# Sixteen bf16 products ahead of a query stage, and a bias scaled one stage earlier

## The chip, the cores and the metric

One core of one Trainium2 chip (eight cores) runs the whole program. The metric is the device time of one execution in microseconds. TensorE is PE in the profile, VectorE is DVE, ScalarE is ACT, GpSimd is POOL and SyncE is SP. TensorE's clock has two levels here, 1.2 and 2.4 GHz, which the profile gives as a granted share of 0.50 and 1.00.

## The reference, cut to what matters

Two layers act on x of 2048 tokens by 128 features. Each normalizes x, scales and shifts it by a modulation, runs an attention part and then an expert part. The change lies in the first layer's second part, a mixture of attention experts. Every token picks the best two of eight query experts, and all tokens share keys and values:

```python
gates = _topk_gates(x @ gate_w, KA)                                  # KA = 2 of EA = 8
q = (jnp.einsum('bsd,edh->bseh', x, q_w) + q_b) * HD ** (-0.5)      # HD = 128
k = x @ k_w + k_b
v = x @ v_w + v_b
scores = jnp.einsum('bqeh,bkh->beqk', q, k)
rel_s = jnp.einsum('bqeh,rh->beqr', q, rel_table)
```

What follows adds a relative-position bias to the scores, takes softmax, applies the values, and sums the two chosen experts' outputs by their gates.

## The kernel before, in words

Activations lie transposed, features on 128 partitions and tokens along 2048 columns, in four blocks of 512. The program is a chain of stages. Each stage is a function that opens one block, in which every engine runs its own list of instructions in order and meets the others through semaphores; at a block's end all engines meet at a barrier. So a stage begins only when the one before it has ended on every engine, and TensorE has no product across a barrier.

The stages around the change, in order:

- `top2_gates` finds for each token the two experts. It leaves, in bf16 and 32 rows by 2048 columns (`rows_bf`), a one-hot row for each expert and each of the two choices.
- `moa_keys` (L850) makes keys and values. For each block TensorE makes one fp32 key product of 128x512 (L864) and four value products of 128x128 (L868), ScalarE adds the key bias (L875), and VectorE adds the value bias (L883) and writes two shifted copies of the keys (L885, L886).
- A block of its own (L1627 to L1630) in which VectorE scales the query bias: one instruction on 128x8 values.
- `moa_queries` (L889) makes the queries of both choices. It runs 32 units, four blocks by eight experts. In a unit TensorE makes the expert's query of all 512 tokens, one fp32 product (L906; the profile shows an fp32 product as two matmuls), and then two mask products in bf16 (L909), which spread a one-hot row of `rows_bf` over all 128 partitions. ScalarE scales the query and adds the bias (L917). VectorE writes it into `queries` where the mask is set, once for each choice: by a multiplication for the first expert (L928), by a predicated copy for the others (L931). Query and mask products go to PSUM banks by turns: two banks `q_ps`, four banks `mask_ps`, of which a unit takes two. From the third unit on TensorE waits for ScalarE's copy and VectorE's picks of two units before.
- `moa_near_bias` (L938) makes 32 products of queries with the bias table (fp32, 128x256, L961). ScalarE copies each out (L971), and after every four copies SyncE stores them to memory (L986) and loads them back along a diagonal (L982).
- `moa_attention` and then `moa_out` (L1143), the routed-output stage. `moa_out` has 32 units too, each with two mask products from `rows_bf` (L1163, as in the query stage) and one fp32 product of 128x512 (L1172); its VectorE work is one multiplication (L1184) and one predicated copy (L1186) in each unit.

No table or planner orders anything here: each engine's order is the order of the code.

Of the kernel before, what the change touches and what calls it, by code (L numbers as in the profile page):

```python
# [16 lines left out]
ALU = mybir.AluOpType  # L17
# [365 lines left out]
D = P  # L383
# [463 lines left out]
EA = 8  # L847


def moa_keys(nc, tag, c, src, k_w, k_bias, v_w, v_bias, rel, keys, values):  # L850


    with ExitStack() as ctx:
        sem = c.semaphores.of(tag)
        k_ps = ctx.enter_context(nc.psum_tensor(tag + "k_ps", [P, 2, QB], F32))
        v_ps = ctx.enter_context(nc.psum_tensor(tag + "v_ps", [P, 2, QB], F32))
        s_k = sem("k_ready"); s_copy = sem("k_copied"); s_v = sem("v_ready"); s_vcopy = sem("v_copied"); s_side = sem("sides_ready")
        block = ctx.enter_context(nc.Block())

        @block.tensor  # L860
        def _(pe):
            for b in range(NB):
                if b >= 2: pe.wait_ge(s_copy, b - 1)
                pe.matmul(k_ps[:, b % 2, :], k_w, src[:, b * QB:(b + 1) * QB], start=True, stop=True).then_inc(s_k, 1)  # L864
                if b >= 2: pe.wait_ge(s_vcopy, b - 1)
                for k in range(4):
                    t = 4 * b + k
                    mm = pe.matmul(v_ps[:, b % 2, k * D:(k + 1) * D], src[:, t * P:(t + 1) * P], v_w, start=True, stop=True)  # L868
                mm.then_inc(s_v, 1)

        @block.scalar
        def _(act):
            for b in range(NB):
                act.wait_ge(s_k, b + 1)
                act.activation(keys[:, 1, b * QB:(b + 1) * QB], k_ps[:, b % 2, :], ACT.Identity, bias=k_bias).then_inc(s_copy, 1)  # L875

        @block.vector
        def _(dve):
            for b in range(NB):
                cols = slice(b * QB, (b + 1) * QB)  # L880
                dve.wait_ge(s_copy, b + 1)
                dve.wait_ge(s_v, b + 1)
                dve.tensor_tensor(values[:, 4 * b:4 * b + 4, :], v_ps[:, b % 2, :].rearrange("p (t d) -> p t d", t=4),  # L883
                                  v_bias[:, :].unsqueeze(1).to_broadcast([P, 4, D]), ALU.add).then_inc(s_vcopy, 1)
                dve.tensor_scalar(keys[:, 0, cols], keys[:, 1, cols], rel[:, 0:1], None, ALU.add)  # L885
                dve.tensor_scalar(keys[:, 2, cols], keys[:, 1, cols], rel[:, 2 * P - 1:2 * P], None, ALU.add).then_inc(s_side, 1)  # L886


def moa_queries(nc, tag, c, src, q_w, q_bias, rows_bf, queries):  # L889

    with ExitStack() as ctx:
        sb = lambda n, s: ctx.enter_context(nc.sbuf_tensor(tag + n, s, F32))
        sem = c.semaphores.of(tag)
        all_q = sb("all_q", [P, 2, QB])
        q_ps = ctx.enter_context(nc.psum_tensor(tag + "q_ps", [P, 2, QB], F32))
        mask_ps = ctx.enter_context(nc.psum_tensor(tag + "mask_ps", [P, 4, QB], F32))
        s_q = sem("q_ready"); s_copy = sem("q_copied"); s_mask = sem("masks_ready"); s_pick = sem("picked")
        units = [(b, e) for b in range(NB) for e in range(EA)]
        block = ctx.enter_context(nc.Block())

        @block.tensor
        def _(pe):
            for i, (b, e) in enumerate(units):
                cols = slice(b * QB, (b + 1) * QB)
                if i >= 2: pe.wait_ge(s_copy, i - 1)
                pe.matmul(q_ps[:, i % 2, :], q_w[:, e, :], src[:, cols], start=True, stop=True).then_inc(s_q, 1)  # L906
                if i >= 2: pe.wait_ge(s_pick, 2 * (i - 1))
                for k in range(2):
                    mm = pe.matmul(mask_ps[:, i % 2 * 2 + k, :], c.pick_bf[0:32, EA * (1 + k) + e, :], rows_bf[:, cols], start=True, stop=True)  # L909
                mm.then_inc(s_mask, 1)  # L910

        @block.scalar
        def _(act):
            for i, (b, e) in enumerate(units):
                act.wait_ge(s_q, i + 1)
                if i >= 2: act.wait_ge(s_pick, 2 * (i - 1))
                act.activation(all_q[:, i % 2, :], q_ps[:, i % 2, :], ACT.Identity, scale=float(D) ** -0.5, bias=q_bias(e)).then_inc(s_copy, 1)  # L917

        @block.vector
        def _(dve):  # L920
            for i, (b, e) in enumerate(units):
                cols = slice(b * QB, (b + 1) * QB)
                dve.wait_ge(s_copy, i + 1)
                dve.wait_ge(s_mask, i + 1)
                for k in range(2):
                    if e == 0:

                        dve.tensor_tensor(queries[:, k, cols], all_q[:, i % 2, :], mask_ps[:, i % 2 * 2 + k, :], ALU.mult).then_inc(s_pick, 1)  # L928
                    else:
                        if k == 0: dve.wait_ge(s_pick, 2 * i)  # L930
                        dve.copy_predicated(queries[:, k, cols], mask_ps[:, i % 2 * 2 + k, :].bitcast(U32), all_q[:, i % 2, :]).then_inc(s_pick, 1)  # L931
# [504 lines left out]
def vector_columns():  # L1436
    at, n = {}, 0
    for name in VECTORS:
        at[name] = n
        n += WIDTHS.get(name, 1)  # L1440
    return at, n
# [68 lines left out]
def adaln_kernel(nc, ins, out):  # L1510

    at, n_vec = vector_columns()
    with ExitStack() as ctx:
        sb = lambda n, s, d=F32: ctx.enter_context(nc.sbuf_tensor(n, s, d))
        dram = lambda n, s, d=F32: nc.dram_tensor(n, s, d, kind="Internal").ap()
        x = sb("x", [P, S])
        vectors = sb("vectors", [P, n_vec])
        consts = sb("consts", [P, sum(w for _, w in CONST_F32)])
        consts_bf = sb("consts_bf", [P, sum(w for _, w in CONST_BF16)], BF16)
        w_mod = sb("w_mod", [P, 2, 6 * D])  # L1520
        w_qkv = sb("w_qkv", [P, 2, 3 * D])
# [11 lines left out]
        c = Constants(consts, consts_bf, Semaphores(nc))  # L1533

        def vec(name, k=0): return vectors[:, at[name] + k:at[name] + k + 1]
        def mod(layer, i): return modulations[:, layer, i:i + 1]

        def start_loads(sp, loads, signal):
            for dst, src in loads: sp.dma_start(dst, src).then_inc(signal, 16)
# [8 lines left out]
        with nc.Block() as block:  # L1548
            @block.sync
            def _(sp):  # L1550
                start_loads(sp, first, s_load)
                start_loads(sp, later, s_later)
                sp.wait_ge(s_load, 16 * len(first))
# [27 lines left out]
        with ExitStack() as own:  # L1581
            t = lambda n: own.enter_context(nc.sbuf_tensor(n, [P, S], F32))
            h, normed, attended = t("h0"), t("normed0"), t("attended0")
# [9 lines left out]
        with ExitStack() as own:  # L1593
            t = lambda n, s=[P, S], d=F32: own.enter_context(nc.sbuf_tensor(n, s, d))
            h, normed = t("h1"), t("normed1")
            rows = t("moa_rows", [32, S]); rows_bf = t("moa_rows_bf", [32, S], BF16); moe_rows = t("moe_rows", [48, S]); moe_rows_bf = t("moe_rows_bf", [48, S], BF16)
            moe_w1 = t("moe_w1", [P, 8, P]); moe_w2 = t("moe_w2", [P, 8, D]); moe_b2 = t("moe_b2", [48, D]); moe_gate = t("moe_gate", [P, 16])
            with ExitStack() as inner:
# [4 lines left out]
                keys = u("keys", [P, 3, S]); values = u("values", [P, NT, D]); queries = u("queries", [P, 2, S])  # L1603
# [18 lines left out]
                layer_norms(nc, "ln3_", c, [(x, h, mod(0, 4), mod(0, 3)), (h, normed, vec("ln1_w"), vec("ln1_b"))])  # L1622
                await_loads(s_w, loads)
                top2_gates(nc, "g1_", c, normed, gate_w[:, :], EA, rows, rows_bf, token_gates=token_gates)
                moa_keys(nc, "keys_", c, normed, kv_w[:, 0, :], vec("k_b"), kv_w[:, 1, :], v_bias, rel, keys, values)
                scaled_q_bias = u("scaled_q_bias", [P, EA])
                with nc.Block() as block:  # L1627
                    @block.vector
                    def _(dve):
                        dve.tensor_scalar(scaled_q_bias[:, :], vectors[:, at["q_b"]:at["q_b"] + EA], float(D) ** -0.5, None, ALU.mult)  # L1630
                moa_queries(nc, "queries_", c, normed, q_w, lambda e: scaled_q_bias[:, e:e + 1], rows_bf, queries)
                with ExitStack() as deep:
                    near = deep.enter_context(nc.sbuf_tensor("near", [P, 2 * NT, WINDOW], F32))
# [95 lines left out]
```

## Time and profile before

| what | value |
|---|---|
| time of the kernel before, median of 3 runs | 2414.3 us |
| lowest and highest of the runs | 2374.29 and 2422.13 us |
| profiled execution, from its first to its last instruction | 2408.5 us |
| TensorE, matmuls busy | 2102.1 us, 87% |
| VectorE busy | 1418.1 us, 59% |
| ScalarE busy | 1063.9 us, 44% |
| mean granted share of TensorE's clock | 0.906 |

The profile is of one execution. Its span goes from the first instruction to the last; what the timed runs have around the span is not listed for it. Busy time is the union of an engine's instructions in a stretch. Matmuls are pipelined and their ends are modelled, so that one matmul's row can reach into the next one's. "Idle before" names how long an engine stood ahead of an instruction and who let it go; PEq is TensorE's own sequencer, here a barrier. An "L" with a number is a line of the kernel before.

### The profile page before, as it was taken

The page shows a single profiled execution, that of the slowest core. Times are in us where ns is not written, and L with a number is a line of the kernel's source. Part 1 is how long each engine was busy: PE and PEld are TensorE (multiplying, and loading weights), DVE is VectorE, ACT ScalarE, POOL GpSimd, SP SyncE. Part 2 cuts the span into 40 slices and gives each one's busy share as a digit, 9 for nine tenths or more (in the row PEclk, how much of TensorE's full clock was granted, in tenths as well). Part 3 has the DMA queues.
Part 4 walks back from the last instruction along what each step waited for, and adds up shares of the span by engine and source line. Part 5 has one row for each costly group of instructions (what it writes and reads, how often), then busy time and mean ns, then how long its engine had stood idle before and what let it go on. Part 6 is the DMA issues. An engine that isn't in the chain of part 4 may idle for free. (4 is left out here: it accounts for less than half of the span.)

```text
span 2408.5 us, 34150 instructions
## 1 busy us (share of the span) xinstructions
PE 2102.1 (87%) x10606; PEld 1028.7 (43%) x10716; DVE 1418.1 (59%) x2936; ACT 1063.9 (44%) x1657; POOL 134.3 (6%) x230
## 2 busy tenths in 40 slices
PE   6499999994887699799999888499999994689998
PEld 4133333331323423577775333133333331366665
DVE  3577777782592444655566634577778771344443
ACT  2166666663333323244432133166666663233332
POOL 0300000000000000000000000300000000011110
PEclk9799999997697756999999998699999997699999
DMA  2401111122001002100000000401111131111110
GB/s 75 126 20 28 29 31 33 31 53 59 0 0 30 12 0 71 53 1 1 1 1 1 1 0 1 131 15 33 30 34 28 28 70 42 33 61 52 40 61 18
DMA packets 41811, 80.19 MB, mean 33 GB/s; under 512 B 9888, under 2 KB 28376, under 8 KB 38104
## 3 DMA queue, kind: packets, MB, share of 16 engines
q1 hardware_dynamic: 41728, 79.14, 12.4%
q8 instruction: 45, 0.74, 0.1%
q14 instruction: 38, 0.31, 0.0%
HBM read 51.26 MB, written 27.59 MB: 33 GB/s over the span
## 5 line engine op out<-in xcount | busy, mean ns | idle before, releaser
L262 DVE TENSOR_REDUCE att_pmax<-att_p 128x1 f32<-128x512 f32 (+3 forms) x1280 | 702.1, 604 | 203.6 <-PE att_p L317 109.5
L291 ACT ACTIVATE att_probs<-att_s 128x1024 f32<-128x1024 f32 (+2 forms) x640 | 543.2, 894 | 341.8 <-PE att_s L334 197.6
L316 PE MATMUL att_p<-att_kb,att_qb 128*128 128x512 bf16 (+3 forms) x1188 | 382.3, 356 | 73.7 <-POOL att_zeros L242 57.6
L333 PE MATMUL att_s<-att_qb,att_kb 128*128 128x512 bf16 (+3 forms) x1262 | 350.9, 348 | 16.5 <-DMA att_qb<-att_turned_a 8.9
L349 PE MATMUL att_acc<-att_probs,att_vb 128*32 128x512 f32 (+3 forms) x2560 | 340.1, 542 | 0.2
L316 PEld LDWEIGHTS att_p<-att_kb,att_qb 128*128 128x128 bf16 x1280 | 113.0, 98 | 389.7 <-DVE att_pmax L262 281.0
L1418 DVE TENSOR_TENSOR exp_hidden<-exp_silu,exp_b_ps 128x512 f32<-128x512 f32 x128 | 88.0, 687 | 159.3 <-PE exp_b_ps L1331 157.0
L1133 ACT ACTIVATE moa_probs<-moa_s_ps,moa_negmax 128x512 f32<-128x512 f32 x128 | 87.8, 697 | 200.8 <-DVE moa_negmax L1103 200.8
L333 PEld LDWEIGHTS att_s<-att_qb,att_kb 128*128 128x128 bf16 x1280 | 117.7, 98 | 129.5 <-ACT att_probs L291 40.6
L1382 ACT ACTIVATE exp_silu<-exp_a_ps 128x512 f32<-128x512 f32 x128 | 76.5, 598 | 175.8 <-PE exp_a_ps L1331 175.8
L1074 PE MATMUL moa_acc<-moa_turned,values 128*128 128x128 f32 x1024 | 142.2, 282 | 4.8 <-DVE moa_turned L1093 3.0
L1052 PE MATMUL moa_s_ps<-keys,queries 128*128 128x512 f32 (+3 forms) x352 | 126.1, 482 | 14.2 <-PEq L945 12.4
L1074 PEld LDWEIGHTS moa_acc<-moa_turned,values 128*128 128x128 f32 x1024 | 124.0, 191 | 31.2 <-DVE moa_turned L1093 25.4
L1344 PE MATMUL exp_o_ps<-exp_hidden,exp_wo_sb 128*128 128x512 f32 x256 | 113.7, 592 | 0.0
L317 PE MATMUL att_p<-consts_bf 128*128 128x128 bf16 x512 | 112.6, 223 | 0.4 <-DVE att_pmax L262 0.4
L334 PE MATMUL att_s<-consts_bf 128*128 128x128 bf16 x512 | 98.8, 221 | 0.9 <-issue 0.9
L294 ACT ACTIVATE att_o_sb<-att_acc 128x512 f32<-128x512 f32 x128 | 76.4, 597 | 23.8 <-PE att_acc L349 23.8
L349 PEld LDWEIGHTS att_acc<-att_probs,att_vb 128*32 128x32 f32 x2560 | 50.6, 108 | 84.3 <-issue 61.1
L1101 DVE TENSOR_REDUCE moa_pmax<-moa_s_ps 128x1 f32<-128x512 f32 x128 | 82.1, 682 | 3.8 <-PE moa_s_ps L1056 3.0
L465 ACT ACTIVATE ln_squares<-ln_centred 128x512 f32<-128x512 f32 x36 | 22.5, 626 | 139.1 <-DVE ln_centred L441 139.1
L1109 DVE TENSOR_REDUCE moa_total<-moa_sums 128x1 f32<-128x4 f32 x32 | 5.0, 157 | 121.4 <-ACT moa_probs L1133 121.4
L1052 PEld LDWEIGHTS moa_s_ps<-keys,queries 128*128 128x128 f32 x352 | 57.0, 193 | 39.0 <-issue 28.2
(229 smaller groups left out, 2695.6 us busy)
## 6 DMA issues: line engine op xcount, KB each, us to landing
o_parts<-att_o_sb SPq DMA_DIRECT2D x128, 72.0 KB
exp_gates<-gate_rows SPq DMA_DIRECT2D x8, 1024.0 KB, 5.8
strips<-o_parts SPq DMA_DIRECT2D x8, 832.0 KB
att_kb<-k_rows SPq DMA_DIRECT2D x32, 192.0 KB, 2.9
att_qb<-q_rows SPq DMA_DIRECT2D x32, 192.0 KB, 3.3
band<-near_band SPq DMA_DIRECT2D x8, 512.0 KB, 4.2
exp_w_sb<-in_L_ffn_w SPq DMA_DIRECT2D x16, 256.0 KB, 2.8
q_rows<-qkv_part_h SPq DMA_DIRECT2D x6, 512.0 KB, 4.7
```

The lines of the kernel that those rows point to most:

```text
L262: dve.tensor_reduce(pmax[:, i, k0//QB:k0//QB+1], p1[:, bank, 0:w], AX.X, ALU.max).then_inc(s_free, 1)
L291: act.activation(probs[:, g%4, 0:w], s2[:, g%2, 0:w], ACT.Exp).then_inc(s_exp, 1)
L316: mm = pe.matmul(p1[:, bank, 0:w], qb[:, u, i*P:(i+1)*P], kb[:, u, k0:k0+w], start=True, stop=True)
L317: if diagonal: mm = pe.matmul(p1[:, bank, w-P:w], ident[:, :], mask_q[:, :], start=False, stop=True, skip_group_check=True)
L333: mm = pe.matmul(s2[:, g%2, a:a+n], kb[:, u, t*P:(t+1)*P], qb[:, u, c*QB+f:(c+1)*QB], start=True, stop=True)
L334: if diagonal: mm = pe.matmul(s2[:, g%2, a:a+P], ident[:, :], mask_k[:, :], start=False, stop=True, skip_group_check=True)
L349: mm = pe.matmul(acc[strip:strip+32, f:QB], vb[:, u, t, :], probs[:, g%4, at[j]:at[j]+w[j]], start=st, stop=last, skip_group_check=True)
L1052: mm = pe.matmul(s_ps[:, k, a - k0:z - k0], q, keys[:, which, a:z], start=(a == k0), stop=True, skip_group_check=True)
L1074: mm = pe.matmul(acc[:, i % 2, 0:P], values[:, 4 * k + j, :], turned[:, k, j * P:(j + 1) * P], start=(k == 0 and j == 0), stop=(k == C - 1 ...
L1133: act.activation(probs[:, i % 2, k * QB:(k + 1) * QB], s_ps[:, k, :], ACT.Exp, bias=negmax[:, i % 2:i % 2 + 1], accum_out=sums[:, i % 2, k ...
L1344: mm = pe.matmul(o_ps[:, b, :], wo_sb[:, u, f, :], hidden[:, b % 2 * F + f, :], start=False, stop=True, skip_group_check=True)
L1418: dve.tensor_tensor(hidden[:, b % 2 * F + f, :], silu[:, k % 4, :], b_ps[:, k % 2, :], ALU.mult).then_inc(s_hidden, 1)
```

## The change

At the start of the query stage TensorE makes sixteen products of the bf16 identity (128 rows) with 512 columns of the table of one-hot rows, all into the fourth bank of `mask_ps`. They wait for nothing, nobody reads what they leave, and the bank is first used for a mask in the second unit. The scaling of the query bias moves from its own block to the front of VectorE's list in the key stage, and that block goes with its barrier. In the kernel after, all later lines stand 6 further down in `moa_queries` and behind it.

```diff
-def moa_keys(nc, tag, c, src, k_w, k_bias, v_w, v_bias, rel, keys, values):
+def moa_keys(nc, tag, c, src, k_w, k_bias, v_w, v_bias, rel, keys, values, q_bias, scaled_q_bias):
...
         @block.vector
         def _(dve):
+            dve.tensor_scalar(scaled_q_bias[:, :], q_bias, float(D) ** -0.5, None, ALU.mult)
             for b in range(NB):
...
+WARMERS = 16
...
 def moa_queries(nc, tag, c, src, q_w, q_bias, rows_bf, queries):
...
         @block.tensor
         def _(pe):
+            for n in range(WARMERS):
+                pe.matmul(mask_ps[:, 3, :], c.ident_bf[:, :], c.pick_bf[:, 0:4, :].rearrange("p k m -> p (k m)"), start=True, stop=True)
             for i, (b, e) in enumerate(units):
...
-                moa_keys(nc, "keys_", c, normed, kv_w[:, 0, :], vec("k_b"), kv_w[:, 1, :], v_bias, rel, keys, values)
                 scaled_q_bias = u("scaled_q_bias", [P, EA])
-                with nc.Block() as block:
-                    @block.vector
-                    def _(dve):
-                        dve.tensor_scalar(scaled_q_bias[:, :], vectors[:, at["q_b"]:at["q_b"] + EA], float(D) ** -0.5, None, ALU.mult)
+                moa_keys(nc, "keys_", c, normed, kv_w[:, 0, :], vec("k_b"), kv_w[:, 1, :], v_bias, rel, keys, values, vectors[:, at["q_b"]:at["q_b"] + EA], scaled_q_bias)
                 moa_queries(nc, "queries_", c, normed, q_w, lambda e: scaled_q_bias[:, e:e + 1], rows_bf, queries)
```

On TensorE, where the key stage ends and the query stage begins (its first unit is shown; a branch row is a block's end or beginning), stands before:

```order
L868 MATMUL keys_v_ps<-kv_w,normed 128x128 x4
L853 UNCONDITIONAL_BRANCH
L901 UNCONDITIONAL_BRANCH
L906 MATMUL queries_q_ps<-normed,q_w 128x512
L909 MATMUL queries_mask_ps<-moa_rows_bf,consts_bf 128x512 x2
```

and now, on the same engine at the same place:

```order
L868 MATMUL keys_v_ps<-kv_w,normed 128x128 x4
L853 UNCONDITIONAL_BRANCH
L905 UNCONDITIONAL_BRANCH
L908 MATMUL queries_mask_ps<-consts_bf 128x512 x16
L912 MATMUL queries_q_ps<-normed,q_w 128x512
L915 MATMUL queries_mask_ps<-moa_rows_bf,consts_bf 128x512 x2
```

The sixteen products stand between the barrier and the first unit; the rest of TensorE's list is as it was.

On VectorE, from the start of the key stage to the first unit of the query stage (the key stage's three instructions come four times), stands before:

```order
L877 UNCONDITIONAL_BRANCH
L883 TENSOR_TENSOR values<-keys_v_ps,v_bias 128x512
L885 TENSOR_SCALAR keys<-keys,rel 128x512
L886 TENSOR_SCALAR keys<-keys,rel 128x512
...
L853 UNCONDITIONAL_BRANCH
L1628 UNCONDITIONAL_BRANCH
L1630 TENSOR_SCALAR scaled_q_bias<-vectors 128x8
L1627 UNCONDITIONAL_BRANCH
L919 UNCONDITIONAL_BRANCH
L928 TENSOR_TENSOR queries<-queries_all_q,queries_mask_ps 128x512 x2
```

and now, on the same engine at the same place:

```order
L877 UNCONDITIONAL_BRANCH
L879 TENSOR_SCALAR scaled_q_bias<-vectors 128x8
L884 TENSOR_TENSOR values<-keys_v_ps,v_bias 128x512
L886 TENSOR_SCALAR keys<-keys,rel 128x512
L887 TENSOR_SCALAR keys<-keys,rel 128x512
...
L853 UNCONDITIONAL_BRANCH
L925 UNCONDITIONAL_BRANCH
L934 TENSOR_TENSOR queries<-queries_all_q,queries_mask_ps 128x512 x2
```

The scaling is now VectorE's first instruction of the key stage, and one pair of branches, the block of its own, is gone.

## Rows read from the trace of the kernel before

**Rows 1.** The page: its first line, and TensorE's clock in 40 slices.

```profile
span 2408.5 us, 34150 instructions
...
PEclk9799999997697756999999998699999997699999
```

**Rows 2.** Stretches: start:end length, PE PEld DVE ACT POOL busy, granted clock, DMA.

```profile
833.70:837.10 3.40, 3.04 (x14) 1.59 (x15) 0.00 (x1) 2.11 (x5) 0.00 (x0) 0.50 0.00 0
...
839.30:846.60 7.30, 7.24 (x40) 5.17 (x40) 4.44 (x9) 2.75 (x4) 0.00 (x0) 1.00 0.00 1
...
848.90:850.80 1.90, 1.82 (x5) 0.67 (x6) 0.00 (x0) 0.69 (x1) 0.00 (x0) 1.00 0.05 9
850.90:944.00 93.10, 91.43 (x124) 18.88 (x122) 42.77 (x64) 21.30 (x31) 0.00 (x0) 0.50 0.00 0
944.00:949.70 5.70, 5.62 (x13) 4.55 (x14) 1.66 (x5) 2.04 (x6) 3.60 (x2) 0.50 0.11 36
949.90:966.00 16.10, 12.13 (x52) 9.06 (x50) 9.81 (x49) 7.63 (x25) 0.00 (x0) 1.00 0.94 300
...
1304.00:1354.00 50.00, 50.00 (x127) 13.28 (x126) 43.39 (x63) 0.00 (x0) 0.00 (x0) 1.00 0.00 0
```

**Rows 3.** Groups by line, 846 to 945 us: busy us, mean ns | idle before.

```profile
L931 DVE COPY_PREDICATED queries<-queries_mask_ps,queries_all_q 128x512 f32<-128x512 uint32 x56 | 37.7, 728 | 45.2 <-PE queries_mask_ps L909 45.2
...
L917 ACT ACTIVATE queries_all_q<-queries_q_ps,scaled_q_bias 128x512 f32<-128x512 f32 x32 | 22.0, 687 | 73.7 <-PE queries_q_ps L906 73.7
```

**Rows 4.** Timeline, start of the query stage: start us, us, engine, line [idle before].

```profile
848.50 0.17 DVE L1630 TENSOR_SCALAR scaled_q_bias<-vectors 128x8 f32<-128x8 f32 x1 [0.32 <-PEq L853]
...
848.98 1.10 PE L906 MATMUL queries_q_ps<-normed,q_w 128*128 128x512 f32 x2 [2.38 <-PEq L1627]
...
850.53 1.83 PE L906 MATMUL queries_q_ps<-normed,q_w 128*128 128x512 f32 x2
850.83 1.29 DVE L928 TENSOR_TENSOR queries<-queries_all_q,queries_mask_ps 128x512 f32<-128x512 f32 x2 [2.15 <-ACT queries_all_q L917]
```

**Rows 5.** Timeline, one unit at half clock, and the last unit.

```profile
859.19 2.08 PE L906 MATMUL queries_q_ps<-normed,q_w 128*128 128x512 f32 x2
...
861.20 1.03 PE L909 MATMUL queries_mask_ps<-moa_rows_bf,consts_bf 32*128 32x512 bf16 x2
...
862.16 2.08 PE L906 MATMUL queries_q_ps<-normed,q_w 128*128 128x512 f32 x2
...
939.29 2.08 PE L906 MATMUL queries_q_ps<-normed,q_w 128*128 128x512 f32 x2
...
942.42 1.34 DVE L931 COPY_PREDICATED queries<-queries_mask_ps,queries_all_q 128x512 f32<-128x512 uint32 x2 [1.62 <-PE queries_mask_ps L909]
...
944.08 9.97 PE L961 MATMUL near_band_ps<-rel,queries 128*128 128x256 f32 x32 [1.75 <-PEq L891]
```

**Rows 6.** Timeline, start of the key stage.

```profile
839.35 1.10 PE L864 MATMUL keys_k_ps<-normed,kv_w 128*128 128x512 f32 x2 [1.72 <-PEq L755]
...
841.45 0.69 DVE L883 TENSOR_TENSOR values<-keys_v_ps,v_bias 128x512 f32<-128x512 f32 x1 [7.75 <-PE keys_v_ps L868]
```

**Rows 7.** Timeline, three units of the routed-output stage at full clock.

```profile
1304.21 0.37 PE L1163 MATMUL mo_mask_ps<-moa_rows_bf,consts_bf 32*128 32x512 bf16 x1
...
1304.51 1.13 PE L1172 MATMUL mo_o_ps<-mo_routed,o_w 128*128 128x512 f32 x2
...
1305.57 0.60 PE L1163 MATMUL mo_mask_ps<-moa_rows_bf,consts_bf 32*128 32x512 bf16 x2
1306.12 1.12 PE L1172 MATMUL mo_o_ps<-mo_routed,o_w 128*128 128x512 f32 x2
...
1307.71 0.70 PE L1172 MATMUL mo_o_ps<-mo_routed,o_w 128*128 128x512 f32 x1
```

**Rows 8.** Timeline, start of the near-bias stage: first copy and first store.

```profile
945.31 0.38 ACT L971 ACTIVATE near_band<-near_band_ps 128x256 f32<-128x256 f32 x1 [3.22 <-PE near_band_ps L961]
...
948.28 3.14 SPq L986 DMA_DIRECT2D band<-near_band  x2
```

## The prediction

> **What bounds the kernel now.** I read the page first: its span, and its line on TensorE's clock, where the fifteenth of forty slices (about 843 to 903 us) stands at 5, the only one there [rows 1]. Then I cut that part of the program into stretches by stage and compared PE's busy time with the granted clock [rows 2]. The key stage runs at 1.00 (2.4 GHz). PE then has no product for 2.38 us [rows 4], resumes, and after 1.9 us at 1.00 drops to 0.50 (1.2 GHz). There it stays for the 93.1 us of the query stage, although PE is busy for 91.43 of them. It rises again only inside the near-bias stage, after 5.62 busy of 5.70 us.
>
> Next, who waits for whom in the query stage. ScalarE's 32 activations wait 73.7 us and VectorE's 56 predicated copies wait 45.2 us, in both cases for PE [rows 3]. So PE sets the pace, and PE's pace is its clock. One unit at half clock goes from the fp32 product at 859.19 to the next at 862.16: 2.97 us [rows 5]. The very first unit, still at full clock, takes from 848.98 to 850.53: 1.55 us [rows 4]. The routed-output stage has the same mix in each unit (one fp32 product of 128x512 in two passes, two bf16 mask products of 32 rows). There the clock stands at 1.00 for the whole 50 us from 1304 to 1354 [rows 2], with units of 1.61 and 1.59 us (from 1304.51 to 1306.12 to 1307.71) [rows 7]. So the same mix is seen at either level for long: the units themselves neither raised a low clock nor lost a high one. What decides the query stage is the level at which its units begin.
>
> **The change, part by part.**
>
> *The block that goes.* Behind the key stage's barrier the scaling starts at 848.50, and behind its own PE's first query product at 848.98 [rows 4]. With one barrier instead of two PE starts where the scaling started: 848.98 - 848.50 = 0.48 us less. The scaling itself (0.17 us) moves to the front of VectorE's key work, where VectorE is idle for 7.75 us until the first value product is there [rows 6]. It costs nothing; without that cover it would cost its 0.17 us. Behind it on VectorE stand only the key stage's own copies. No DMA and no instruction of SP, POOL or ACT is moved; each of them passes one barrier fewer.
>
> *The sixteen products.* They stand first on PE's queue, wait for nothing, and everything in the stage is behind them: the first fp32 product, hence ScalarE's and VectorE's first units. They are on the path in full. The trace has no product of 128 rows by 512 columns bf16 in a row of sixteen; the nearest are the mask products, also 512 columns bf16. At full clock a pair takes 0.60 and one alone 0.37, so one more costs 0.23 us [rows 7]: 16 x 0.23 = 3.7 us. The upper bound from the same kind is half clock: from the mask pair's start at 861.20 to the next fp32 product at 862.16 is 0.96 us [rows 5], 0.48 each: 7.7 us. Below 3.7 us it can't fall, since the two passes of the row's pair already follow each other without a hole. I take 3.7, since the key stage before it is at 1.00. Bank 3 of the mask tile, which they fill, is next written by PE itself in unit 1, in order, so no wait is added.
>
> *What they do to the clock.* Without a product PE now stands for 2.38 - 0.48 = 1.9 us. A pause of 1.72 us ahead of the key stage did not lower the clock, behind it came the key stage with PE busy 7.24 of 7.30 us; the pause of 2.38 us did, behind it came thin units [rows 2, 4, 6]. The new pause lies between the two and dense work follows. And if it falls all the same, the products then run at half clock and last up to 7.7 us without a hole: the clock has risen after 3.04 busy of 3.40 us ahead of the key stage, and after 5.62 of 5.70 us in the near-bias stage [rows 2]. So the units should begin at 1.00 in either case, at a cost between 3.7 and 7.7 us, nearer the first.
>
> *The units.* Before: first fp32 product 848.98, 32nd 939.29, so 90.31 us for 31 steps [rows 4, 5]. After: 31 steps at 1.60 us, the value of the routed-output stage, which has waits in every unit as this one has: 49.6 us. The other end is 1.55, this stage's own first unit without waits: 48.1 us. That is -40.7 (or -42.3). Next late after PE would be VectorE, 1.34 us a pair [rows 5], and ScalarE with 0.69 [rows 3]: both under 1.60, so PE still sets the pace and no new wait shows.
>
> *The tail.* From the 32nd fp32 product to the first near-bias product it was 944.08 - 939.29 = 4.79 us. At full clock VectorE starts 850.83 - 848.98 = 1.85 us after its unit's fp32 product, works 1.34 us, and 944.08 - (942.42 + 1.34) = 0.32 us are the barrier [rows 4, 5]: 3.51 us, so -1.3.
>
> *The near-bias stage.* Its first 5.7 us ran at half clock [rows 2]; that can give back at most half, 2.85 us. The first store went out 948.28 - 944.08 = 4.20 us after the first product. It waits for four copies, each of 0.38 us behind its product; all but the last copy goes at PE's pace, so half of 4.20 - 0.38 falls away: 1.9 us [rows 5, 8]. After that the stores and loads chain it, so the gain stays between 1.9 and 2.85; I take 2.4. The lower end is 0, if the loads were late for another reason.
>
> Sum: -0.5 + 3.7 - 40.7 - 1.3 - 2.4 = -41.2 us. On the profiled execution's span of 2408.5 that is 2367.3. The median of the runs shown, 2414.3, is 5.8 above this span (the page lists nothing of what lies around it); the same difference gives 2373.1, say 2373. The unknown parts reach from -44.4 (units at 1.55, near-bias at its bound) to -34.8 (products at half clock, nothing from near-bias): 2370 to 2379.5.
>
> **A rule against the change.** In every unit PE waits for VectorE or ScalarE and goes round the PSUM banks. In the routed-output stage it does the same, and the clock stays at 1.00 for 50 us [rows 2, 7]. The Trainium skill, "TensorE: Matmul & The Clock Gate", section "A second HAM failure mode: psum-queue depth-cycling", says that small idles of PE between groups of products that cycle through banks make the clock swing between its two levels. By that rule the units would not keep what the sixteen products give; the trace of this kernel's sister stage disagrees, so it becomes a rival with a small chance. The same page of the Trainium skill, section "Part 1: The HAM clock gate", says that low is the default and that activity releases it; by that rule the query stage would have risen by itself, and the 93.1 us at 0.50 with PE busy nearly throughout disagree. The sum rests on the level at the start alone, as the rows show it.
>
> **The rivals.**
>
> 1. *The clock swings within the stage.* Half the units at each level: 31 x (2.97 + 1.60)/2 = 70.8 us, -19.5 instead of -40.7, tail and near-bias halved: -0.5 + 3.7 - 19.5 - 0.6 - 1.2 = -18.1, 2396 us. For it: waits in each unit. Against it: the 50 us of the routed-output stage. Chance 0.05.
>
> 2. *Slower: the clock falls behind the sixteen products as it fell behind the key stage.* The place is the first units after them, which have the holes. Then 3.7 - 0.5 = 3.2 us are paid and the units stay as they were: 2417.5; with the products at half clock 2421.5. It decides if the thin first units, not the pause, lowered the clock at 850.8: before, both came together, and the trace shows 1.9 us of units at 1.00 ahead of the fall. Against it: thin units of the same mix hold for 50 us in the routed-output stage [rows 2]. Chance 0.07.
>
> 3. *The gain is already there in some runs.* The runs before lie 48 us apart, and the lowest, 2374.29, is 40 below the median; a query stage at full clock without the sixteen products would lie 41.2 + 3.2 = 44.4 below. If that is what it is, the pause only sometimes lowers the clock, the change makes the good case the rule, and the time is 2374.3 + 3.2 = 2377.5. For it: the size of the gap. Against it: one profile can't show it. It gives nearly the forecast's time, so it shares its chance.
>
> 4. *More than 2%.* That needs 2366.0 or less: the full bound of -44.4 gives 2369.9, and the rest would have to come from the runs' own spread (2414.3 and 2422.1 lie 7.8 apart). Chance 0.12.
>
> **How the numbers follow.** Forecast (with rival 3) 0.73, own range 2366 to 2384: the bounds above, widened by half the 7.8 us spread and a little for the clock's course in later stages, whose start moves. Rival 1 0.05, rival 2 0.07, rival 4 0.12, anything else 0.03. To hold 8 in 10 I go from 2360 (into rival 4) to 2396 (rival 1); rival 2 is left out. A measurement of this kernel tells about 2% from no change, 48 us: the forecast of -41 lies within it. Faster by over 2%: rival 4 and a little, 0.14. Slower by over 2%: none of the cases reaches 2462, 0.02. Within: 0.84.
>
> **What would show it.** In the profile after: the clock 1.00 from the sixteen products to the near-bias stage; units of 1.55 to 1.61 us; VectorE's and ScalarE's waits for PE cut to a third or less; PE's pause ahead of the query stage 1.9 us; sixteen products in 3.7 us; first store 2.3 us after the first near-bias product, where it was 4.2. Wrong if the clock line still shows 0.50 for most of the query stage (rival 2) or alternates (rival 1); mis-sized if units take over 1.7 us at 1.00, or the products 7 us.

## The result and the profile after

| what | before | after |
|---|---|---|
| median of the 4 runs of each, made side by side | 2394.3 us | 2398.89 us |
| lowest and highest | 2374.04 and 2422.13 us | 2390.85 and 2403.49 us |
| profiled execution, span | 2408.5 us | 2389.1 us |

The ratio after to before is 1.0103 (95% interval 1.0069 to 1.0137): it sets the runs after against the two runs of before near 2374, since runs over 1.5% above a kernel's fastest are left out of such comparisons. By 2% that is "same", but the interval lies on the slow side. The forecast was 2373, with a range of 2360 to 2396; 2398.89 lies above it. The profiled execution of before, on which the sum was made, is one of its longer ones.

Two parts of the page first, TensorE's clock in 40 slices and, in the list of DMA queues (packets, MB, share), the queue that brings instructions:

```profile
span 2389.1 us, 34170 instructions
...
PEclk8799999998698698999999896899999997699999
...
q14 instruction: 59, 0.48, 0.1%
```

In the first line of 40 slices the 5 of [rows 1] is gone, so the query stage got what the change was for. A few other digits differ by one or two, but in the stretch where the time will turn out to be lost (slices 27 to 33) stands nothing but 9, as before. Still the span is 22 us longer than 2367.3, the forecast for it. The other line is a hint: q14 carried 59 packets, and 38 in the kernel before.

First the places that the change aimed at. Timeline of the start of the query stage, after (start us, us, engine, line [idle before]), with the last unit and what follows:

```profile
837.08 1.10 PE L864 MATMUL keys_k_ps<-normed,kv_w 128*128 128x512 f32 x2 [1.41 <-PEq L755]
...
846.44 3.40 PE L908 MATMUL queries_mask_ps<-consts_bf 128*128 128x512 bf16 x15 [2.12 <-PEq L853]
...
849.68 1.02 PE L912 MATMUL queries_q_ps<-normed,q_w 128*128 128x512 f32 x2
...
851.16 1.12 PE L912 MATMUL queries_q_ps<-normed,q_w 128*128 128x512 f32 x2
...
852.75 1.12 PE L912 MATMUL queries_q_ps<-normed,q_w 128*128 128x512 f32 x2
...
898.83 1.13 PE L912 MATMUL queries_q_ps<-normed,q_w 128*128 128x512 f32 x2
...
902.37 5.42 PE L967 MATMUL near_band_ps<-rel,queries 128*128 128x256 f32 x24 [1.88 <-PEq L895]
...
904.78 2.10 SPq L992 DMA_DIRECT2D band<-near_band  x2
...
934.57 2.05 PE L1058 MATMUL moa_s_ps<-keys,queries 128*128 128x128 f32 x4 [13.20 <-PEq L951]
```

A unit takes 1.59 us (851.16 to 852.75) where it took 2.97 [rows 5]. The sixteen products take 846.44 to 849.68, 3.24 us (the trace holds 15 of their records). From the first key product to the first near-bias product it was 104.73 us (839.35 to 944.08, [rows 5, 6]); now it is 65.29: 39.4 less. Three stretches of the query stage (length, PE PEld DVE ACT POOL busy, granted clock) and two groups by line say the same:

```profile
849.00:853.00 4.00, 4.00 (x13) 1.34 (x12) 1.28 (x2) 1.36 (x2) 0.00 (x0) 1.00 0.00 0
853.00:898.00 45.00, 45.00 (x114) 11.41 (x113) 37.90 (x57) 19.25 (x29) 0.00 (x0) 1.00 0.00 0
898.00:903.00 5.00, 3.12 (x10) 1.12 (x10) 3.56 (x6) 1.37 (x2) 0.67 (x1) 1.00 0.00 0
```

```profile
L937 DVE COPY_PREDICATED queries<-queries_mask_ps,queries_all_q 128x512 f32<-128x512 uint32 x56 | 37.6, 725 | 7.1 <-ACT queries_all_q L923 7.1
...
L923 ACT ACTIVATE queries_all_q<-queries_q_ps,scaled_q_bias 128x512 f32<-128x512 f32 x32 | 22.0, 687 | 34.5 <-PE queries_q_ps L912 34.5
```

The clock stands at 1.00 from end to end, against 0.50 in [rows 2]. VectorE's copies waited 45.2 us for TensorE [rows 3], now 7.1, and for ScalarE.

Then a place that the prediction had not looked at: the second layer's attention. Its first score product and the next stage's first product stand, after and then before:

```profile
1496.91 0.27 PE L316 MATMUL att_p<-att_kb,att_qb 128*128 128x128 bf16 x1 [28.60 <-POOL att_zeros L242]
...
2005.24 0.56 PE L626 MATMUL out_bias_ps<-vectors,w_out 128*128 128x1 f32 x2 [6.79 <-PEq L138]
```

```profile
1539.45 0.27 PE L316 MATMUL att_p<-att_kb,att_qb 128*128 128x128 bf16 x1 [28.56 <-POOL att_zeros L242]
...
2023.88 0.56 PE L626 MATMUL out_bias_ps<-vectors,w_out 128*128 128x1 f32 x2 [6.79 <-PEq L138]
```

The stage takes 508.3 us, and took 484.4. That is 23.9 us more, in code that the diff does not touch. The timelines at the first return of VectorE's loop in that stage, after:

```profile
1604.42 0.17 DVE L276 TENSOR_REDUCE att_negmax<-att_pmax 128x4 f32<-128x16 f32 x1
1607.47 0.29 DVE L262 TENSOR_REDUCE att_pmax<-att_p 128x1 f32<-128x128 f32 x1 [2.88 <-issue]
1610.01 2.08 DVE L262 TENSOR_REDUCE att_pmax<-att_p 128x1 f32<-128x256 f32 x4 [2.24 <-issue]
...
1695.49 0.17 DVE L276 TENSOR_REDUCE att_negmax<-att_pmax 128x4 f32<-128x16 f32 x1
1698.48 0.29 DVE L262 TENSOR_REDUCE att_pmax<-att_p 128x1 f32<-128x128 f32 x1 [2.82 <-issue]
```

and the same place before:

```profile
1647.49 0.17 DVE L276 TENSOR_REDUCE att_negmax<-att_pmax 128x4 f32<-128x16 f32 x1
1648.45 2.28 DVE L262 TENSOR_REDUCE att_pmax<-att_p 128x1 f32<-128x128 f32 x5 [0.79 <-PE att_p L317]
...
1733.05 0.17 DVE L276 TENSOR_REDUCE att_negmax<-att_pmax 128x4 f32<-128x16 f32 x1
```

The last instruction of the loop's body is the reduction of L276. Before, VectorE goes on 0.79 us later, as soon as TensorE gives it a product. After, it stands for 2.88 us and, one instruction later, for 2.24, and the releaser is "issue": nothing in the program keeps it. One pass of the loop lasts 1733.05 - 1647.49 = 85.56 us before and 1695.49 - 1604.42 = 91.07 after. What moves in that hole is instructions. The DMA queues in the 8 us after the first return (packets, MB, share):

```profile
DMA packets 3, 0.02 MB, mean 3 GB/s; under 512 B 0, under 2 KB 0, under 8 KB 0
...
q14 instruction: 3, 0.02, 0.9%
```

Three packets of 8192 bytes each, the only traffic; before, the 8 us behind the same return (1647 to 1655) hold 28 packets of data and none of instructions. Over each of the four passes from one return to the next q14 carries five packets after and none before, which makes 20 of the 21 that the page counts more. TensorE, which waits for VectorE's reductions to free its banks, gets holes too, and then loses its clock. One pass of the loop in each kernel, after and then before:

```profile
1787.00:1879.00 92.00, 87.02 (x577) 32.66 (x587) 68.11 (x133) 57.76 (x73) 3.34 (x15) 0.96 0.14 27
```

```profile
1818.00:1904.00 86.00, 84.56 (x583) 32.05 (x585) 68.25 (x133) 58.02 (x74) 3.34 (x15) 1.00 0.15 29
```

VectorE's work is the same in both. PE is busy for longer, because its clock is at 0.96 on average and not at 1.00, and idle for longer (5 us instead of 1.4). A slice of the page rounds 0.96 to 9 as well, which is why the clock line does not show it.

The balance of the two profiled executions: the key stage begins 2.3 us earlier for reasons ahead of the change (839.35 and 837.08), keys and queries -39.4, near-bias stage -1.2 (from 33.36 to 32.20 us, first product to the next stage's first), second layer's attention +23.9, the rest -0.4: -19.4 us, which is 2389.1 - 2408.5.

### The profile page after: what moved, and what is told of

It is laid out like the page before. It is cut to its first block and busy times, and to the rows that moved or that the text cites. A ratio compares the mean times of both kernels' runs of the same rounds, so it can differ in the third digit from the quotient of the medians.

```text
span 2389.1 us, 34170 instructions
## 1 busy us (share of the span) xinstructions
PE 2071.1 (87%) x10621; PEld 1025.4 (43%) x10732; DVE 1419.4 (59%) x2936; ACT 1064.7 (45%) x1657; POOL 134.4 (6%) x230
```

## The experiments

The theory: removing the block makes VectorE's list shorter, all that stands behind it moves up, and the loop of the second layer's attention comes to lie across one piece of 8192 bytes more than before, so that each return to its start must fetch instructions again. With an instruction taken as 64 bytes a piece is 128 instructions (the starts in the table further down bear that out); the loop's body is 266 in the trace, two pieces and 10 more. VectorE runs 4953 instructions in the trace before and 4951 after. The first rival was that the sixteen products, which change when and at what clock later stages start, cost that time. A second is the list of another engine: the barrier that goes was on every engine's list, and ScalarE's is two shorter as well (3482 and 3480).

The expectations of e1 to e4 count otherwise than the text: the attention stage from 13.1 us earlier (521.4 and 497.5 us are the 508.3 and 484.4 here), the packets with those that ran ahead of the span (62 and 44 for 59 and 38), and VectorE's list with branch labels (4 shorter, not 2). They call q14 VectorE's queue; the page names it only as one of two instruction queues.

### The two halves of the change apart

e1 makes the change without the products:

```diff
-WARMERS = 16
+WARMERS = 0
```

> The kernel after without its sixteen products; the scaling stays in the key stage. Two theories of where half of the gain went: in the second layer's attention (521.4 us from its start to the next stage, 497.5 before), where VectorE stands still at each return to the start of its loop while instruction transfers of 8192 bytes run. Theory layout: VectorE's stream ahead of that loop is 4 instructions shorter without the block, so the loop lies differently against those transfers; then here too: about 521 us, 62 transfers of 8192 bytes where before has 44. Rival products: the sixteen products shift TensorE's own stream or the time of everything behind them; then here 497.5 us and 44 transfers. Both: without the products the query stage's clock is left to the pause of 1.9 us, so the total is either near 2394 or near 2435 by layout, near 2371 or near 2412 by the rival.

e2 keeps the block of the kernel before and adds only the sixteen products (L908 of after).

> The kernel before with the sixteen products alone; the block of its own stays, so VectorE's stream is that of before. Theory layout: attention 497.5 us, 44 transfers of 8192 bytes, query stage at clock 1.00 with units of 1.59 us, total 2366 to 2372, all runs within 10 us of each other as far as the query stage decides. Rival products: attention about 521 us and 62 transfers, total 2391 to 2403 as the kernel after.

Measured: e1 has a ratio of 1.0086 (1.0049 to 1.0122), a profiled span of 2391.4 us, 58 packets on q14 and 509.9 us in the second attention stage. e2 has 1.0015 (0.999 to 1.0041), 2374.5 us, 38 packets and 483.2 us. The stall goes with the block, not with the products. Eight of e2's ten runs took 2372 to 2382 us and two 2417 and 2421, where 2366 to 2372 and one group were expected.

In e1 TensorE's pause ahead of the query stage is 1.91 us:

```profile
845.07 1.10 PE L912 MATMUL queries_q_ps<-normed,q_w 128*128 128x512 f32 x2 [1.91 <-PEq L853]
846.10 0.60 PE L915 MATMUL queries_mask_ps<-moa_rows_bf,consts_bf 32*128 32x512 bf16 x2
846.63 1.13 PE L912 MATMUL queries_q_ps<-normed,q_w 128*128 128x512 f32 x2
```

In this execution the units kept 1.00 without any product ahead of them. Four of e1's eight runs, however, took 2438 to 2448 us, some 50 more than the other four.

The profile of e2 shows what the products do when the clock is low. There the pause ahead of them is 2.73 us, and they begin at half clock; stretches of e2, from the first of them and behind them:

```profile
848.40:852.00 3.60, 3.60 (x10) 1.41 (x10) 0.00 (x0) 0.00 (x0) 0.00 (x0) 0.57 0.02 5
852.00:906.00 54.00, 52.11 (x136) 13.61 (x134) 42.73 (x64) 21.98 (x32) 0.16 (x1) 1.00 0.00 0
```

They take 4.78 us (848.40 to the first query product at 853.18) where they take 3.24 at 1.00, and the units then run at 1.00.

### The place of the loop alone

e3 is the kernel after with four instructions of VectorE that write an unused tile, at the start of the second layer's attention and ahead of its loop; e4 is the kernel before with 124 of them. No other engine's list changes.

```diff
+        PAD = 4 if tag == "att1_" else 0
+        pad = sb("pad", [P, max(PAD, 1)], F32)
...
         @block.vector
         def _(dve):
+            for k in range(PAD): dve.memset(pad[:, k:k + 1], 0.0)
```

> The kernel after with four VectorE memsets of an unused tile (128x1 each) at the start of the second attention, where VectorE waits some 28 us for its first products anyway: the loop lies again where it lay before. Theory layout: attention 497.5 us, 44 transfers, total 24 us under the kernel after, 2366 to 2379. Rival products: nothing changes, 521 us, 2391 to 2403.

> The kernel before with 124 such memsets at the same place: no product, no edit of the change, but VectorE's loop moved by 124 instructions, which against pieces of 128 instructions of 64 bytes (8192 bytes) is the same place as 4 fewer. Theory layout: the stop at each return appears in a kernel without any part of the change, attention about 521 us, 62 or 63 transfers, total 24 above the kernel before, 2398 or 2434 to 2446. Rival products: 497.5 us and the times of the kernel before.

Measured: e3 takes 2372.55 us (ten runs from 2365.25 to 2378.45), 26 less than the kernel after, ratio 0.9997 (0.9976 to 1.0019); second attention stage 485.0 us, 38 packets. Four more instructions, on VectorE alone, made the kernel 26 us faster, which settles the second rival too. Its timeline at the return reads as that of before:

```profile
1609.28 0.17 DVE L279 TENSOR_REDUCE att_negmax<-att_pmax 128x4 f32<-128x16 f32 x1
1610.24 2.28 DVE L265 TENSOR_REDUCE att_pmax<-att_p 128x1 f32<-128x128 f32 x5 [0.79 <-PE att_p L320]
```

e4, which has nothing of the change, has the stall: ratio 1.0064 (1.0044 to 1.0084), 59 packets, a stage of 498.9 us:

```profile
1610.85 0.17 DVE L279 TENSOR_REDUCE att_negmax<-att_pmax 128x4 f32<-128x16 f32 x1
1613.90 0.62 DVE L265 TENSOR_REDUCE att_pmax<-att_p 128x1 f32<-128x128 f32 x2 [2.88 <-issue]
1616.39 1.95 DVE L265 TENSOR_REDUCE att_pmax<-att_p 128x1 f32<-128x384 f32 x4 [1.86 <-issue]
```

The stall was forecast, but at some 24 us; it cost 14.5 here and 23.9 in the kernel after. The difference goes with the clock: three of e4's passes between returns take 88.8 to 89.0 us at a granted clock of 1.00, 3.3 us more than 85.56, and those of the kernel after take 91.1 to 91.8 us at 0.96 to 0.98. Why the clock held in e4 is not shown.

### How far the place decides

e5, e6 and e7 are e3 with 2, 64 and 116 such instructions.

> The kernel after, with 2 unused VectorE instructions ahead of the second layer's attention loop. The question is how sharp the edge is. Straddle theory: the loop's body is 266 instructions, two pieces of 128 and 10 more; VectorE stands still only where the body reaches into a fourth piece of 128 (8192 bytes), which holds for 9 or 10 starts of 128. Shifts of 0 (stall) and 4 (none) lie on either side of an edge, so 2 comes out wholly as one or the other: second attention stage near 508 us with 58 instruction transfers on VectorE's queue and a span near 2391, or near 485 us with 38 and a span near 2371, nothing between. Rival (each instruction of shift takes its part of the stall): a stage near 496 us and a span near 2381.

> The same with 64 such instructions, half a piece. Straddle theory: no stall, second attention stage near 485 us and 3 to 5 us of its start for the instructions themselves, 38 transfers, span near 2374. Rival (half of all starts stall): the stage near 508 us, 58 transfers, span near 2395.

> The same with 116, which is 12 instructions short of a whole period, so the body ends ahead of the fourth piece. Straddle theory: no stall, 485 us plus some 8 us for the instructions, 38 transfers, span near 2378. Rival (half of all starts stall, or every shift of that size, as 124 ahead of the loop of the kernel before did): near 508 us plus 8, 58 transfers, span near 2399.

Measured: second attention stages of 483.3, 483.1 and 484.6 us, with 38, 39 and 39 packets; none has the stall. So two instructions decide (e5: 2370.32 us, one run), and only a small part of all places is bad. e6 took 2380.07. e7 missed its time (2420.81), but not in that stage: there the routed-output stage ran at half clock from end to end. Stretches of e7:

```profile
1266.00:1358.00 92.00, 92.00 (x125) 20.22 (x124) 42.93 (x62) 0.00 (x0) 0.00 (x0) 0.50 0.00 0
```

and of e8 (below), where the stage is as in [rows 2]:

```profile
1253.00:1308.00 55.00, 53.42 (x132) 13.89 (x130) 46.92 (x68) 0.00 (x0) 0.00 (x0) 1.00 0.00 0
```

The stage lasted 100.0 us in e7 and 56.4 in e8, 43.6 more. That is the fault of the query stage in its sister, with the same list of instructions in both and a busy PE.

### The stall moved to the other layer

e10 puts 27 such instructions at the start of the first layer's attention, which had never stalled, and none into the second's; e12 puts 24 there.

```diff
-        PAD = 4 if tag == "att1_" else 0
+        PAD = 27 if tag == "att0_" else 0
```

> The kernel after, with 27 unused VectorE instructions at the start of the first layer's attention instead, which puts that layer's loop (start at 44 of 128 before) at 71 of 128, inside the stretch that stalls (75 did, 77 and 79 did not), and the second layer's at 102, outside it. Straddle theory: the stall changes layers. First attention stage from 484 to some 500 to 510 us, second attention stage back to 485, about 58 instruction transfers on VectorE's queue, span 2385 to 2396. Rival (only the second layer's loop, for a reason of its own, stalls): first stage stays at 484; second is 485 or 508.

> e10 with 24 unused instructions in place of 27. e10 missed, and the built program, counted without its branch labels, says why it can have: the loops that stall start at 61 (the kernel after) and 59 (e4) of 128, those at 63, 65, 125, 49 and 36 don't, and e10's first-layer loop came to lie at 63, not within. With 24 it starts at 60, and the second layer's at 85. Straddle theory: now the first layer's loop stalls, first attention stage from 484 to 498 to 510 us, second near 484, 55 to 60 instruction transfers on VectorE's queue, span 2385 to 2400. Rival (the place in the piece doesn't decide, the first layer's loop can't stall): first stage 484, 38 transfers, span near 2372.

Measured: e10 moved nothing: 483.8 us in the first attention stage, 483.4 in the second, 38 packets, 2378.25 us. The place had been counted with the branch labels, which don't count. This is the loop's start counted without them, as the instructions of VectorE ahead of it (those that earlier loops repeat taken once; the traces list as many), its value modulo 128, and what was seen:

| kernel | start | modulo 128 | stall |
|---|---|---|---|
| after (second layer) | 1853 | 61 | yes |
| e4 (second layer) | 1979 | 59 | yes |
| e12 (first layer) | 188 | 60 | yes |
| before, e5 (second layer) | 1855 | 63 | no |
| e10 (first layer) | 191 | 63 | no |
| e3 (second layer) | 1857 | 65 | no |
| e7 (second layer) | 1969 | 49 | no |
| e6 (second layer) | 1917 | 125 | no |
| all without instructions added there (first layer) | 164 | 36 | no |

e12 was chosen by this table, and with 3 instructions fewer than e10 the first layer's loop stalls: 508.3 us against 483.8, the second's 483.1, 58 packets, 2407.93 us. The timeline of VectorE at the first return in the first layer, e12:

```profile
208.97 0.17 DVE L279 TENSOR_REDUCE att_negmax<-att_pmax 128x4 f32<-128x16 f32 x1
212.07 0.29 DVE L265 TENSOR_REDUCE att_pmax<-att_p 128x1 f32<-128x128 f32 x1 [2.93 <-issue]
214.29 2.08 DVE L265 TENSOR_REDUCE att_pmax<-att_p 128x1 f32<-128x256 f32 x4 [1.93 <-issue]
```

and e10's:

```profile
207.19 0.17 DVE L279 TENSOR_REDUCE att_negmax<-att_pmax 128x4 f32<-128x16 f32 x1
208.15 2.28 DVE L265 TENSOR_REDUCE att_pmax<-att_p 128x1 f32<-128x128 f32 x5 [0.79 <-PE att_p L320]
```

So the place of the loop, by steps of 128 instructions, is the cause, in either layer, with or without the rest of the change. Steps of 64 do not fit: e6's 1917 would lie at 61 as the kernel after does, and does not stall. e12's span, 2406.2 us, was 6 us above what was expected. In its profile the key stage takes 12.3 us at a granted clock of 0.76, where e10 has 9.4 at 1.00, and the near-bias stage 34.7 and not 32.8, so most of it lies there.

### What the products are worth

e8 is e3 without the products. e9 is e5 with a second set of sixteen, at the start of the routed-output stage:

```diff
         def _(pe):
+            for n in range(WARMERS):
+                pe.matmul(mask_ps[:, 3, :], c.ident_bf[:, :], c.pick_bf[:, 0:4, :].rearrange("p k m -> p (k m)"), start=True, stop=True)
             for i in range(len(units) + 1):
```

e11 is the kernel of e5 again, timed beside it.

> The kernel after with the 4 VectorE instructions of e3 and without the sixteen products: only the block that goes and the loop where it lay before. It tells what the products buy. If they buy safety from the low clock: the runs fall in two groups, one near 2368 (the 3.2 us of the products less than e3's 2372) and one some 44 higher near 2412, the upper with a third to a half of the runs; mean near 2385. Rival (the shorter pause of TensorE is enough, the products buy nothing): all runs near 2368 to 2370.

> The kernel after, with 2 unused VectorE instructions ahead of the second layer's attention loop (no stall, as in e5) and the same sixteen products at the start of the routed-output stage as well, which in e7 ran 95.6 us at half clock. If runs near 2415 to 2420 come from that stage, and products ahead of it hold its clock as they hold the query stage's: all runs in one group near 2374 (e3's 2372.5 and 3.2 us more). If the stage can still fall behind them: one or two runs in ten near 2418. If the routed-output stage was not the reason: as many upper runs as e11.

> The kernel of e5 again, timed: the kernel after without the stall and without a second set of products. It says what the change is worth once the loop lies well, and how often a run still falls into the upper group. Straddle theory: most runs near 2372, at most one or two in ten near 2417 (the routed-output stage at half clock); beside e9 it prices the second set at 3.2 us.

Measured: e8's twelve runs are nine from 2361.01 to 2373.4 and three from 2409.7 to 2424.21; ratio 0.9983 (0.9972 to 0.9995). e11's twelve all lie from 2367.82 to 2379.25, median 2373.05; ratio 1.0014 (1.0002 to 1.0026). e9's eight lie from 2371.6 to 2382.71, median 2378.17; ratio 1.003 (1.0013 to 1.0047). Its routed-output stage takes 59.7 us and not 56.4, so a set costs 3.3 us; the other 2 us between the medians of e9 and e11 lie elsewhere. Whether the second set protects its stage is not shown, since e11 had no run that needed it.

The first set does protect, by the count. All kernels without it (before, e1, e4, e8) together had 39 of 103 runs over 30 us above their lowest group; those with it had 3 of 49. Among runs made side by side it was 11 of 30 (before) against 2 of 20 (e2, e3), and 6 of 21 (before) against 0 of 21 (e9, e10, e11). One of the 3 is e7, where the profile shows the query stage at 1.00 and the routed-output stage at fault; the other two are e2's, and no trace of them was taken. Of the long executions without the products only the profiled one of before has a trace; that the query stage is what makes the 39 long is inferred from the size of the gap. That the products can raise a low clock ahead of the units is shown in e2's profile.

## Why the prediction was wrong, step by step

**The units, the tail and the level: right.** Forecast -40.7 for the units; measured 31 steps from 849.68 to 898.83, 49.15 us against 90.31, -41.2. Tail 3.54 us against the forecast of 3.51. Clock 1.00 throughout: rivals 1 and 2 are out.

**The products and the block: right in sum.** 3.24 us against 3.7, which had been called the least possible. The pause ahead of them is 2.12 and not 1.9; other executions with the block gone have 1.91 (e1 without products, e5 with them) and 2.12 (e3, e11). Together 3.0 us, forecast 3.2. That the units begin at 1.00 also when the products begin at half clock, for a cost between 3.7 and 7.7 us, is what e2 shows, at 4.8.

**The near-bias stage: half.** The first store comes 2.41 us behind the first product (904.78 - 902.37), which is the 1.8 us gained that were worked out as 1.9, but at the stage's end only 1.2 us are left, not 2.4. The step that what is gained ahead of the first store stays did not hold in this pair. In the thirteen profiled executions whose units ran at 1.00 the stage takes 31.5 to 34.7 us, 32.1 in the middle, and before there is the one value of 33.36, so the size of this term is not well known.

**Waits cut to a third: half.** VectorE's fell to 7.1 of 45.2, ScalarE's only to 34.5 of 73.7. A unit of 1.59 us with 0.69 us of ScalarE's work leaves 0.9 in each of 32.

**The step that failed: "It costs nothing".** It was said of the scaling that moves, and with it "No DMA and no instruction of SP, POOL or ACT is moved; each of them passes one barrier fewer". Both look at when an instruction runs. Neither asks where it lies. "Behind it on VectorE stand only the key stage's own copies" overlooks that the whole rest of VectorE's list stands behind the block that goes. That list is two instructions shorter now, and the four returns of the second layer's loop then cost 23.9 us. The sum of -41.2 lacked this term. With it the sum is -17.3, or 2391 from the same execution's span; the measured span is 2389.1. With the loop put back e3 takes 2372.55 and e11 2373.05, forecast 2373. That they agree to half a microsecond is luck in part: the forecast set the time 5.8 us above the span, while in every profiled run since it lies 1.7 to 1.8 above, and in spans it was 2367.3 against 2370.8 (e3) and 2374.8 (e11).

**An error in the sum's lower end.** Units at 1.55 us and the near-bias stage at its bound give -0.5 + 3.7 - 42.3 - 1.3 - 2.85 = -43.25, not the -44.4 of the prediction. The lower end of the unknown parts, and the 2369.9 of rival 4, should be some 1.1 us higher. It decides nothing here.

**The number it was subtracted from: the premise of rival 3 was right.** The sum was made on an execution with the query stage at half clock and taken from a median of three runs of which two were as long. Of all 73 runs of the kernel before in this study 45 took 2361 to 2380 us, 25 took 2414 to 2429 and 3 took 2464 to 2466. So most executions of the kernel before seem to have had the gain already, and the change without the stall saves some 45 us in two of five runs and costs about 3 in the others: e11 is 1.0014 of the shorter ones. As rival 3 had it, "the change makes the good case the rule".

**What the Trainium skill says of the stall.** "Runtime: NRT & Kernel Launch", section "Instruction fetch mechanics", states that most engines hold two blocks of instructions of 16 KiB, that the next one is fetched in order, and that a taken branch to a block no longer held must wait for its fetch. The trace agrees on the stall at a taken branch and on the transfer behind it. It disagrees on the size: on q14 the transfers are of 8192 bytes, and the bad places come back after 128 instructions, not 256: the starts 1853 and 188 both stall, those at 1855 and 191 don't. In pieces of 128 instructions these are neighbours (61, 60, 63, 63); in blocks of 256 the first two would be 127 apart (61 and 188).

**What stays open.** The upper edge of the bad places lies between 61 and 63, the lower one only somewhere between 49 and 59; that the body touches a fourth piece there fits (it can for 9 starts of 128), but where the pieces begin in memory was not seen. Nor is it shown why the same list of instructions, behind the same pause, keeps the clock in one execution and loses it in another. A pause of 2.38 us stood ahead of the query stage in the profile of before, which lost the clock, and also in that of e4, which kept it.

## What to carry to other kernels

When an edit changes the number of instructions of an engine ahead of a loop, the loop moves in instruction memory: look at its first instructions behind each return in the trace, for idle time put down to "issue" and for packets of the instruction queue, and try the kernel with two or four idle instructions more ahead of the loop before you judge the edit. Before you take a gain from a profile, learn from several runs whether that execution is the usual one; a gain that is the difference between two levels of the clock is worth only its share of the runs. A few dense products ahead of a stage of thin ones cost 3 us here and took the share of long runs from 39 of 103 to 3 of 49.

## What the runs showed of the hardware that was not expected

A loop of 266 instructions on VectorE goes on behind its return as soon as its next product is there, or stands for 2.8 to 2.9 us and again for about 2, depending on a shift of two instructions. At each bad return q14 carries three or four packets of 8192 bytes, and five over the whole pass; in a pass of a loop that lies well it carries none. Over the whole run the page counts 58 or 59 against 38 or 39. Four such returns cost 14.5 us in e4, 23.9 in the kernel after and 24.5 in e12; in the latter two TensorE's clock falls to 0.50 behind the holes that they tear, and in e4's three passes between returns it does not. In the kernel after, behind the second return:

```profile
1698.00:1699.00 1.00, 0.17 (x1) 0.11 (x2) 0.29 (x1) 0.00 (x0) 0.00 (x0) 1.00 0.02 8
1699.00:1700.00 1.00, 1.00 (x4) 0.19 (x2) 0.00 (x0) 0.00 (x0) 0.00 (x0) 0.56 0.00 0
1700.00:1701.00 1.00, 0.16 (x1) 0.00 (x0) 0.24 (x1) 0.80 (x1) 0.00 (x0) 0.50 0.00 0
...
1704.00:1706.00 2.00, 2.00 (x10) 0.91 (x10) 1.10 (x3) 0.60 (x1) 0.00 (x0) 0.51 0.00 0
```

And the routed-output stage, which the prediction took as its witness that this mix of products holds the clock, lost it for the whole stage in e7.
